# A kernel's front: slot list by one-hot products on TensorE in place of 64 scatters, and the queues of the front reordered

### What is the reference?

```python
xn = layernorm(x)                                    # 2048 tokens x 512
def attention(xn):                                   # 8 heads of 64
    xx = shift_by_one_token(xn) - xn
    xq, xk, xv = (xn + xx*x_q) @ Wq.T, (xn + xx*x_k) @ Wk.T, (xn + xx*x_v) @ Wv.T
    qb, kb = 2*schmitt(xq) - 1, 2*schmitt(xk) - 1    # recurrent in time: 1 if > th, 0 if < -th, else the bit before
    a = softmax(causal(qb @ kb.T)) @ sigmoid(xv)
    return emb1*a + emb0*(1 - a)
def ffn(xn):
    h1 = gelu(mean_over_tokens(xn) @ te_W1.T + te_b1)
    dom = softmax(h1 @ te_W2.T + te_b2) @ affinity.T
    logits = xn @ Wr.T + 0.5*dom                     # 64 experts
    idx = top_k(logits + router_bias, 4)
    w = softmax(logits)[idx]; w = w / (sum(w) + 1e-8)
    out = sum over the 4 of w * ((silu(xn @ Wg[e]) * (xn @ Wu[e])) @ Wd[e])
    for i in range(2): out = out + (silu(xn @ Sg[i]) * (xn @ Su[i])) @ Sd[i]
    return out
out = x + attention(xn) + ffn(xn)
```

### What does the change do?

The list is made on chip. For each of the 64 columns of pairs VectorE writes two fp16 matrices of 128 x 128: `place_h` (is this the place of the pair in its slot?) and `slot_h` (is this its slot?, times the token number); TensorE multiplies the two and adds all 64 products in one PSUM bank (`list_tokens`), and VectorE copies the bank to `table`. This is done in four parts, one after each of four projections. The scatters, the DRAM table and its traffic are gone. In the queues of all engines the order of the front is new: the first weights are loaded and split earlier, the mixing and splitting of the next group stands ahead of the routing steps, the second halves of the routing softmax move to later groups (the shift after the scans of group 7, the weights after those of group 8), and the transposes of the first eight tiles use four PSUM banks. The stores of the bits and the first expert loads change their order on SyncE.

```diff
@@ -191,13 +190,14 @@
         lg = reg_b[:, 1088:2112].rearrange("p (t e) -> p t e", t=NT)
         ex = reg_b[:, 2112:3136].rearrange("p (t e) -> p t e", t=NT)
         left = reg_b[:, 5184:6272].rearrange("p (t e) -> p t e", t=NT)
+        place_h = [reg_b[:, a:a + 1024].bitcast(F16).rearrange("p (j n) -> p j n", n=P) for a in (3136, 0)]
+        slot_h = [reg_b[:, a:a + 1024].bitcast(F16).rearrange("p (j n) -> p j n", n=P) for a in (4160, 5184)]
         sel = reg_b[:, 6272:6784].bitcast(BF16).rearrange("p (t e) -> p t e", t=NT)
         weight = reg_b[:, 7168:8192].rearrange("p (t e) -> p t e", t=NT)
         wr_sb = reg_c[:, 0:256].rearrange("p (c n) -> p c n", c=DC)
         h1b = reg_c[:, 256:512].rearrange("p (j n) -> p j n", j=2)
         bounds = reg_c[:, 512:4608].rearrange("p (r b n) -> p r b n", r=DC, b=2)
         te1_sb = reg_c[:, 512:1536].rearrange("p (c n) -> p c n", c=DC)
-        logits_sb = reg_c[:, 3584:4608].rearrange("p (t e) -> p t e", t=NT)
         state = reg_c[:, 4608:6656].rearrange("p (r n) -> p r n", r=DC)
         w_raw = [reg_c[:, 1536:3584].rearrange("p (c n) -> p c n", c=DC), reg_c[:, 4608:6656].rearrange("p (c n) -> p c n", c=DC),
                  reg_c[:, 4608:6656].rearrange("p (c n) -> p c n", c=DC)]
...
@@ -343,22 +341,20 @@
         @block.sync
         def _(sp):
             xv = x.rearrange("(t p) d -> p t d", p=P)
+            def load_weights(m):
+
+                sp.dma_start(w_raw[m], wqkv[m]).then_inc(w_in[m], 16)
+
             for g in range(NCH):
                 sp.dma_start(xs[:, g * TPC:(g + 1) * TPC, :], xv[:, g * TPC:(g + 1) * TPC, :]).then_inc(x_in[g], 16)
                 if g == 0:
+                    sp.dma_start(cols_sb[:, :], cols).then_inc(cols_in, 16)
                     sp.dma_start(wr_sb, wr).then_inc(wr_in, 16)
-                    sp.dma_start(cols_sb[:, :], cols).then_inc(cols_in, 16)
-
-            def load_weights(m):
-
-                sp.dma_start(w_raw[m], wqkv[m]).then_inc(w_in[m], 16)
-
-            load_weights(MATRICES[0])
+                if g == 1:
+                    load_weights(MATRICES[0])
             sp.dma_start(te1_sb, te1).then_inc(te_in, 16)
             sp.dma_start(te2_sb[:, :, :], te2).then_inc(te2_in, 16)
             sp.dma_start(rows_sb[:, :], rows.to_broadcast([P, ROW_COLS])).then_inc(rows_in, 16)
-            sp.wait_ge(table_clear, 1)
-            sp.dma_start(table_dram.rearrange("(p s) r -> p (s r)", p=P), table[:, :]).then_inc(table_zero, 16)
             xnv = xn_dram.rearrange("(t p) d -> p t d", p=P)
             for g in range(NCH):
                 sp.wait_ge(xn_ok[g], TPC)
...
@@ -392,20 +388,20 @@
                 sp.dma_start(xT_dram[t], xnT[:, :, 1 + t * P:1 + (t + 1) * P]).then_inc(xT_out, 16)
             for c in range(NCH):
                 store_values(c)
-            sp.wait_ge(eidrow_ok, 1)
-            store_bits(0, 0)
+            for c in range(NCH):
+                store_bits(0, c)
             sp.wait_ge(weight_ok, 1)
             sp.dma_start(xnv[:, :, D:XROW], weight).then_inc(weight_out, 16)
+            sp.wait_ge(eidrow_ok, 1)
+            sp.wait_ge(list_ps, NCH)
             for s in range(4):
                 load_expert(s, s)
-            store_bits(0, 1)
+            store_bits(1, 0)
             sp.wait_ge(weight_out, 16)
             sp.wait_ge(xT_out, 16 * NT)
             sp.dma_start(xtile[:, :, :], xT_dram[0]).then_inc(xtile_in, 16)
             load_shared(0)
-            store_bits(0, 2)
-            store_bits(0, 3)
-            for c in range(NCH):
+            for c in range(1, NCH):
                 store_bits(1, c)
             load_shared(1)
             sp.wait_ge(bits_out[1], 16 * NCH)
...
@@ -517,13 +513,6 @@
             pool.tensor_tensor(span[:, :], cols_sb[0:VW, COL_E1:COL_E1 + H], cols_sb[0:VW, COL_E0:COL_E0 + H],
                                ALU.subtract).then_inc(scale_ok, 1)
             pool.memset(vals[:, :, :, :].rearrange("p h t v -> p (h t) v")[:, :, DH:VW], 1.0).then_inc(ones_ok, 1)
-            pool.wait_ge(table_zero, 16)
-            pool.wait_ge(pair_ok, 1)
-            for t in range(NT):
-                for k in range(K):
-                    pool.indirect_dma_start(out=table_dram, out_offset=bass.IndirectOffsetOnAxis(ap=row_of[:, t, k:k + 1], axis=0),
-                                            in_=token[:, t:t + 1], in_offset=None).then_inc(table_out, 16)
-
             def gather(s, r):
                 own.step(pool.tensor_copy(idx_now[:, r:r + 1], table[:, bass.ds(s, 1)]))
                 pool.nop(nofuse=True)
...
@@ -531,11 +520,9 @@
                                         in_offset=bass.IndirectOffsetOnAxis(ap=idx_now[:, r:r + 1], axis=0)).then_inc(
                     xg_in[r], 16)
-            pool.wait_ge(table_out, 16 * K * NT)
-            pool.dma_start(table[:, :], table_dram.rearrange("(p s) r -> p (s r)", p=P)).then_inc(table_in, 16)
             pool.wait_ge(xn_out, 16 * NCH)
             pool.wait_ge(weight_out, 16)
-            pool.wait_ge(table_in, 16)
+            pool.wait_ge(table_ok, 1)
             pool.wait_ge(mixed, NG)
             pool.wait_ge(xT_out, 16 * NT)
             for s in range(4):
...
@@ -660,35 +645,35 @@
                 for t in range(c * TPC, (c + 1) * TPC):
                     transposed(t)
+            weights_high(MATRICES[0])
             transposed_group(0)
             own_share(0)
             transposed_group(1)
-            weights_high(MATRICES[0])
             input_high(0)
             own_share(1)
+            transposed_group(2)
+            input_high(1)
+            own_share(2)
+            transposed_group(3)
+            values(0)
             token_sums(0)
-            transposed_group(2)
-            transposed_group(3)
-            input_high(1)
-            values(0)
+            input_high(2)
             token_sums(1)
-            own_share(2)
+            own_share(3)
+            weights_high(MATRICES[1])
             act.wait_ge(lg_ps, 1)
-            act.activation(logits_sb, psum[:, 4:6, :].rearrange("p b (t e) -> p (b t) e", e=E), ACT.Copy).then_inc(lg_read, 1)
+            act.wait_ge(xn_out, 16 * NCH)
+            act.activation(lg, psum[:, 4:6, :].rearrange("p b (t e) -> p (b t) e", e=E), ACT.Copy).then_inc(lg_read, 1)
+            values(1)
             act.wait_ge(h1_ps, 1)
-            act.wait_ge(cols_in, 16)
             for j in range(2):
                 g = act.activation(h1[:, j:j + 1], psum[:, 6, j:j + 1], ACT.Gelu, bias=cols_sb[:, COL_B1 + j:COL_B1 + j + 1],
                                    scale=1.0 / N)
             g.then_inc(h1_ok, 1)
-            input_high(2)
-            own_share(3)
-            values(1)
+            input_high(3)
+            own_share(4)
             act.wait_ge(z_ok, 1)
             act.activation(td[:, 4:8], td[:, 0:4], ACT.Exp, bias=td[:, 8:9], accum_out=td[:, 9:10]).then_inc(z_exp, 1)
-            weights_high(MATRICES[1])
-            input_high(3)
-            own_share(4)
             weights_high(MATRICES[2])
             values(2)
             input_high(4)
...
@@ -698,10 +683,11 @@
             own_share(6)
             for g in range(NCH, NG - 1):
                 both_bounds(g)
-                if g == NCH:
-                    act.activation(ex, ex, ACT.Exp).then_inc(lg_exp, 1)
                 input_high(g + 2)
                 own_share(g + 3)
+                if g == 2 * NCH:
+                    act.wait_ge(lg_shift, 1)
+                    act.activation(ex, ex, ACT.Exp).then_inc(lg_exp, 1)
                 signs(g)
             def expert_high(s, f, cols, done, used):
...
@@ -889,25 +876,38 @@
                 if b == NT - 1:
                     mm.then_inc(lg_ps, 1)
+            def list_tokens(i):
+
+                pe.wait_ge(listed, i + 1)
+                for j in range(TPC * K):
+                    mm = pe.matmul(psum[:, 6, P:2 * P], place_h[i % 2][:, j, :], slot_h[i % 2][:, j, :],
+                                   start=i == 0 and j == 0, stop=i == NCH - 1 and j == TPC * K - 1)
+                mm.then_inc(list_ps, 1)
+
             warm(24)
-            for t in range(2 * TPC):
+            for t in range(TPC):
                 transpose_tile(t)
-                if t >= 2:
-                    logits(t - 2)
+            for b in range(2):
+                warm(2)
+                logits(b)
+            for t in range(TPC, 2 * TPC):
+                transpose_tile(t)
+            for b in range(2, 6):
+                logits(b)
                 warm(2)
             pe.wait_ge(mixed, 1)
-            warm(8)
+            warm(6)
             pe.wait_ge(mix_high, 1)
-            warm(8)
+            warm(6)
+            pe.wait_ge(xT_ok, 2 * TPC)
             for n in range(DC):
                 project(0, [n])
                 for t in (2 * TPC + 2 * n, 2 * TPC + 2 * n + 1):
                     transpose_tile(t)
-                    logits(t - 2)
-            project(1, [0])
```

(108 more changed lines are left out.)

### Where does the old version spend its time?

The page is one execution under the profiler, slowest core; times in us unless marked ns, Lnnn a source line. Parts: engine busy times, 40 slices in busy tenths (PEclk is TensorE's granted clock), DMA queues, the critical chain, the costliest instruction groups (busy, mean ns, idle before and its releaser), DMA issues.

```text
span 1177.9 us, 23215 instructions
## 1 busy us (share of the span) xinstructions
PE 1099.0 (93%) x7034; PEld 894.2 (76%) x7034; DVE 902.6 (77%) x1744; ACT 884.6 (75%) x1575; POOL 427.7 (36%) x413
## 2 busy tenths in 40 slices
PE   7897799379999999999999999999998999999998
PEld 5675578267999999999999999999984555555555
DVE  6455898358888788878887888788865877887877
ACT  3584598457777777777777777777767999999997
POOL 3000788743333333333333333333314888700000
PEclk9988899779999999999999999999998999999999
DMA  7731161368888888888888888988869999921301
GB/s 290 250 108 37 38 215 54 125 190 327 295 292 276 311 292 297 271 312 299 287 278 308 298 279 286 310 291 291 280 197 260 160 149 138 164 53 46 130 6 36
DMA packets 99630, 251.07 MB, mean 213 GB/s; under 512 B 13680, under 2 KB 34416, under 8 KB 99200
## 3 DMA queue, kind: packets, MB, share of 16 engines
q1 hardware_dynamic: 78048, 195.84, 48.6%
q0 software_dynamic: 21536, 54.64, 19.5%
HBM read 191.03 MB, written 59.41 MB: 213 GB/s over the span
## 4 chain that ended last, share of the span: by engine, by line
PE 68%; ACT 6%; issue 3%; DVE 2%; DMA 1%; POOL 0%; ACTq 0%; POOLq 0%; DVEq 0%
PE psum L849 56%; PE psum L961 5%; PE psum L1046 4%; ACT ph L817 3%; PE psum L974 2%; ACT pf L815 2%; DMA sraw<-wshared 1%; PE psum L1049 0%; DVE sw_r L1281 0%; PE psum L1072 0%; ACT osb L805 0%; DVE pl L1390 0%; ACT v_r L795 0%; DVE acc L1380 0%; DMA xg<-xn_dram,idx_now 0%
## 5 line engine op out<-in xcount | busy, mean ns | idle before, releaser
L1276 DVE TENSOR_TENSOR ew_r<-eraw,ew_r 128x1024 fp32r<-128x1024 f32 (+1 forms) x256 | 245.0, 957 | 76.1 <-ACT ew_r L710 65.1
L849 PE MATMUL psum<-ph,v_r 128*65 128x512 f32 (+3 forms) x640 | 218.3, 390 | 0.4
L710 ACT ACTIVATE ew_r<-eraw 128x1024 fp32r<-128x1024 f32 (+1 forms) x256 | 215.6, 843 | 2.8 <-issue 2.8
L849 PE MATMUL psum<-ew_r,xT_r 128*128 128x256 f32 x1536 | 215.9, 290 | 1.5 <-issue 1.5
L849 PE MATMUL psum<-sw_r,xst_r 128*128 128x256 f32 x1536 | 216.3, 291 | 0.5
L1390 DVE TENSOR_TENSOR pl<-pf,ph 128x1024 fp32r<-128x1024 f32 (+1 forms) x160 | 176.1, 1117 | 52.3 <-ACT ph L817 49.4
L849 PEld LDWEIGHTS psum<-ew_r,xT_r 128*128 128x128 f32 x1536 | 192.3, 191 | 13.5 <-issue 1.9
L849 PEld LDWEIGHTS psum<-sw_r,xst_r 128*128 128x128 f32 x1536 | 193.0, 192 | 1.9 <-DVE sw_r L1281 1.8
L528 POOL COPY idx_now<-table 128x1 uint32 (+1 forms) x128 | 73.2, 572 | 313.8 <-DVE chosen L1297 312.0
L530 POOL DMA_INDIRECT xg<-xn_dram,idx_now x128 | 136.2, 1064 | 101.5 <-POOL idx_now L528 95.7
L815 ACT ACTIVATE pf<-psum 128x1024 f32<-128x1024 f32 (+1 forms) x160 | 154.2, 979 | 14.5 <-PE psum L1046 13.8
(11 more groups left out here) (164 smaller groups left out, 1675.8 us busy)
## 6 DMA issues: line engine op xcount, KB each, us to landing
eraw<-wexperts SPq DMA_DIRECT2D x128, 768.0 KB, 6.9
y_dram<-ysb SPq DMA_DIRECT2D x128, 256.0 KB, 5.3
sraw<-wshared SPq DMA_DIRECT2D x8, 768.0 KB, 7.4
v_dram<-vals SPq DMA_DIRECT2D x4, 1040.0 KB, 4.9
vraw<-v_dram SPq DMA_DIRECT2D x8, 520.0 KB, 7.5
reg_b<-x SPq DMA_DIRECT2D x4, 1024.0 KB, 9.4
xn_dram<-reg_b SPq DMA_DIRECT2D x4, 1024.0 KB, 5.9
xT_dram<-xnT SPq DMA_DIRECT2D x16, 256.0 KB, 3.9
```

The source lines that it names most:

```text
L710: act.activation(ew_r[f % 2][:, 0, cols], eraw[:, f % 4, cols], ACT.Copy).then_inc(done, 1)
L849: mm = pe.matmul(dst, lhs[a], rhs[b], start=first and n == 0, stop=last and n == 2)
L1276: dve.tensor_tensor(ew_r[f % 2][:, 1, cols], eraw[:, f % 4, cols], as_f32(ew_r[f % 2][:, 0, cols]), ALU.subtract).then_inc(done, 1)
```

### How fast was the old version?

| stretch, us | PE busy | DVE busy | ACT busy | POOL busy | granted PE clock | GB/s |
|---|---|---|---|---|---|---|
| 0 to 30 | 22.38 | 18.92 | 10.86 | 9.45 | 0.94 | 284 |
| 30 to 60 | 23.87 | 12.74 | 15.55 | 0.00 | 0.98 | 256 |
| 60 to 90 | 28.94 | 17.66 | 24.70 | 0.00 | 0.91 | 96 |
| 90 to 120 | 19.61 | 16.82 | 10.95 | 0.00 | 0.83 | 60 |
| 120 to 150 | 24.06 | 27.00 | 18.01 | 24.21 | 0.83 | 13 |
| 150 to 180 | 29.36 | 30.00 | 29.08 | 26.34 | 1.00 | 211 |
| 180 to 210 | 30.00 | 23.93 | 24.16 | 24.50 | 1.00 | 53 |
| 210 to 240 | 6.51 | 8.92 | 9.47 | 20.30 | 0.65 | 125 |
| 240 to 270 | 25.86 | 21.38 | 21.57 | 14.08 | 0.84 | 254 |
| 270 to 300 | 27.36 | 25.25 | 21.87 | 8.94 | 0.94 | 295 |

### Faster or slower?

New time over old: 0.9856, so faster.

The changed kernel took 1156.97 us (median of 4 runs, 1156.74 to 1158.34) beside 1174.56 us before: a ratio of 0.9856, 95% interval 0.9841 to 0.9872, or 17.6 us less. In a second session it took 1153.78 us beside 1174.71 us, 0.9827 (0.9797 to 0.9857). The profiled execution took 1157.14 us and its span is 1155.4 us. The one of before, at 1179.96 us, was 5.4 us over its median, so the two traces differ by 5 us more than the times do.

What follows compares the result with a forecast made beforehand. The prediction took TensorE, and almost as much VectorE, to bound the kernel up to the projections' end, then the wait for the scattered list. It summed 1175 - 22 - 3 + 3 = 1153 us, put at 1151 us, range 1139 to 1160 us.

Steps and rivals of the forecast that it cites:

- 15 us for closed gaps: Front: the reordering closes gaps such as 9.6 us before the first query group, perhaps 15 us with slow products after them.
- 12 us given back by VectorE: Query and key groups: 128 added comparisons make VectorE set the pace from the fifth group, giving back about 12 us.
- 22 us off the wait: After the last projection: TensorE's 25.7 us wait for gathered tokens shrinks to 2 us, plus 2 us for scans.
- 3 us lost on loads: After the start: the first eight shared-weight loads no longer run ahead during the 25.7 us wait, losing about 3 us.
- 2 us more by judgement: Total: lowered from the summed 1153 us to 1151 us because the early gaps may close more than counted.
- 3 us net for everything else: Projections: closed gaps of 15 us against about 12 us given back by VectorE, so net 3 us earlier.
- the one gap of 9.6 us and slow products: Before and after the first query group: the 9.6 us gap and slow products behind it, perhaps 15 us together.
- three groups of 14 us: Query and key groups: 32 comparisons, estimated at 4.2 us, lengthen three groups to 14 us against TensorE's 10.9 us.
- two of 13.5 and 15.1 us with the routing softmax: Query and key groups: two more groups take pieces of the routing softmax on VectorE, 3.7 and 5.3 us.
- The price of a comparison: VectorE: each comparison priced like a maximum of 64 elements, 0.13 us, so 32 comparisons are 4.2 us.
- VectorE as the pacing engine: Query and key groups: from the fifth group VectorE, not TensorE at 10.9 us a group, sets the pace.

### Why was the prediction right in its total and wrong in its parts?

The forecast was 1151 us (1139 to 1160); measured were 1156.97 us and, in a second session, 1153.78 us.

**The main cause.** The gain comes from the new order of the queues; the products add nothing that can be measured. With the scatters put back and only the order changed the kernel took 1152.96 us (0.9827 of before); with the list by products in the old order it took 1177.81 us (1.0032). Before, the front ended with a serial chain: routing, 64 scatters on GpSimd, gather. The new order has the token-expert pairs ready for the scatters at 102.1 us, where two traces of the old order have them at 120.9 and 117.0 us. So the chain starts 15 to 19 us earlier, and it ran 5 us shorter (107.5 against 112.6 us). The products remove the chain, but put 24.8 us of comparisons on VectorE. It then has no free time and ends the front just as late: the first expert product comes at 219.5 to 221.8 us with products and at 220.7 us with scatters. With 120 of the 128 comparisons left out, and the 60 products that go with them, the kernel took 1135.38 us: the comparisons cost 18 to 22 us of time. The products are not what costs it: with all of them in place TensorE still stood idle for 2.1 to 3.7 us behind each part of them.

**How the total came out near.** The forecast added four terms: 15 us for closed gaps, 12 us given back by VectorE, 22 us off the wait, 3 us lost on loads, together 22 us less, and 2 us more by judgement. The traces have about 29, 23, 16 and 0 to 1.5 us. The first two terms were 14 and 11 us too small and lie on opposite sides, so they nearly cancel: that the total came near is in good part luck. And the forecast gave the gain to the removed scatters, with 3 us net for everything else; it did not ask what the order alone would bring, which was 20.1 us (1173.09 to 1152.96).

**The wait at the end: forecast, 25.7 us shrink to 2 us, with 2 us more for scans, so 22 us come off.** The idle time of TensorE from the last projection to the first expert product, 27.3 us before (25.73 + 1.52), became 11.0 us (2.87 + 8.16), and 8.8 us (0.60 + 8.16) in the second session: 16 to 18 us came off. The mechanism was right: with 32 of the 64 scatters left out in the old order the kernel took 1154.75 us, 18.3 us less. The tail was mis-sized: even there TensorE stood 6.4 us behind the last projection. The last scans take 4.8 us on VectorE, then ScalarE turns their results into bits for 2.0 us, and then both engines split the first tokens into high and low parts. In the changed kernel ScalarE also stood 6.4 us for a store of k bits behind the expert loads. With that store moved ahead the front was 1.8 to 2.8 us shorter, but the kernel took 1153.79 us, within the spread of the changed kernel.

**The new order and VectorE: forecast, the reordering closes gaps of perhaps 15 us, and VectorE gives back about 12.** Right in direction, both sizes about half of the truth. The first query group started 29.2 us earlier (96.8 against 125.9 us; 25.3 and 27.0 us against two other traces of the old order), and the projections ended 6.4 us earlier, so 22.8 us were given back. The forecast had counted the one gap of 9.6 us and slow products. Before, TensorE also stood 6.7 and 4.0 us in two gaps ahead of that one; after, it stood at most 2.5 us anywhere between its first product and the first query group. The 12 us do not follow from the forecast's own numbers either: three groups of 14 us, and two of 13.5 and 15.1 us with the routing softmax, against 10.9 us each, make 16 us. With the measured 15.7 us for the three they make 21 us.

**The price of a comparison: forecast, the 0.13 us that a maximum of 64 elements costs.** It cost 0.16 us with one scalar and 0.22 us with two, 6.2 us for 32 instead of 4.2, and the groups became 15.7 us long instead of 14. VectorE as the pacing engine was right: 15.73 of 15.73 us busy. The Trainium skill, page "VectorE: DVE Perf Modes", in its section on the TRN2 errata, gives SBUF instructions `58 + FD/Accel` cycles and advises tiles of 512 elements or more; by that, an estimate, 128 elements take 0.09 us in the fourfold mode and 0.19 us without one. The measured mean of the two kinds, 0.19 us, lies at the latter, though neither kind does alone; no run here changes the size of a comparison, so how much of its price is fixed is not shown.

**The shared-weight loads: forecast, about 3 us are lost.** From the first product of slot 0 to that of slot 8 it took 47.7 us before (244.84 to 292.57) and 49.2 us after (221.79 to 270.98), but 47.5 us in the second session: 0 to 1.5 us, so a loss is not shown.

**What one trace could not tell the forecast.** It read its rows from an execution that was 5.4 us over the median. With 32 scatters left out, and nothing changed ahead of them, the first scatter came 3.9 us earlier (117.0 against 120.9 us), and the 32 scatters kept their pace (the last of them started 63.2 us behind the first, against 63.5 us). So most of those 5.4 us lie ahead of the scatters, in a stretch that the forecast took as given, and the traces before and after differ by about 5 us more than the times do. How the miss of 6 us in the first session divides among the terms stays open.

### What carries over to other kernels?

Before removing a slow chain that ends a stage, ask what it would bring just to start it earlier, and what the replacement costs the engine that comes next: here both ways end within about a microsecond of each other. Work moved to an engine that is 100% busy in that stage is paid nearly in full (24.8 us of comparisons, about 20 us of time); whether the same comparisons would be free in VectorE's idle stretches was not tried. Where a change mixes an order and a method, test each alone before crediting either. And where a forecast adds large terms of both signs, a total that comes near proves none of them.

### What did the runs show of the hardware that was not expected?

GpSimd's scatters were slower the busier VectorE was. The same instruction in three stretches of the kernel before (duration in ns least/median/most, first and last start), and the windows of the same stretches (length; then busy us of TensorE, its weight loads, VectorE, ScalarE and GpSimd; then the granted clock of TensorE, the DMA share and GB/s):

```profile
L524 POOL DMA_INDIRECT table_dram<-token,row_of x29: 954/1452/4299, 120.9 to 176.1; - x29
L524 POOL DMA_INDIRECT table_dram<-token,row_of x23: 954/1034/4299, 176.1 to 214.7; - x23
L524 POOL DMA_INDIRECT table_dram<-token,row_of x14: 954/958/1932, 214.7 to 232.5; - x14
```

```profile
120.91:176.10 55.19, 49.52 (x209) 40.57 (x210) 52.19 (x53) 43.19 (x59) 46.65 (x29) 0.91 0.36 116
176.10:214.70 38.60, 38.60 (x172) 31.98 (x171) 31.43 (x29) 32.77 (x45) 31.91 (x22) 1.00 0.18 55
214.70:232.50 17.80, 1.81 (x8) 1.15 (x7) 5.31 (x5) 4.78 (x7) 13.84 (x13) 0.62 0.52 164
```

From start to start that is 1.97 us (55.2 / 28) with VectorE 95% busy, 1.75 us (38.6 / 22) with it 81% busy, and 1.37 us (17.8 / 13) with it 30% busy; with the new order 1.83 us (42 steps from 102.1 to 178.9) and 1.35 us (11 steps from 193.7 to 208.6). TensorE, ScalarE and the DMA share do not follow that order: the first two were busiest in the middle stretch, and the DMA share was highest in the fastest. In the regular groups one scatter in four is the longest, and it lies across VectorE's 128x2048 product (158.14 to 160.40 us) and ends 0.8 us behind it; the same pair comes again 9.56 us later, in the next group:

```profile
156.94 4.29 POOL L524 DMA_INDIRECT table_dram<-token,row_of  x1 [0.30 <-issue]
158.14 2.26 DVE L1140 TENSOR_TENSOR mix_r<-mraw,mix_r 128x2048 fp32r<-128x2048 f32 x1
```

The Trainium skill, page "SBUF — State Buffer", section "SBUF: two separate sides", says that GpSimd and VectorE share a pair of ports by an exclusive lock, and that GpSimd "cannot write the descriptors" of its DMAs while VectorE runs an instruction in a 2-port mode. The trace agrees that scatters are slower beside a busy VectorE; whether any instruction beside them ran in such a mode no run here shows, and VectorE's work was not varied to show the cause.

The stores of k bits, 512 KB each, landed in a median of 3.1 us before; in the changed kernel the first of them, queued behind four expert loads of 768 KB, took 11.08 us.
